# A decoder layer with a state-space mixer: decay rates from DRAM instead of TensorE, another order for the outputs, and keys stored chunk by chunk

## The chip, the cores and the metric

One core of one Trainium2 chip runs the whole program. The metric is device time in microseconds (us), lower is better. The engines are TensorE (PE; its weight loads are PEld), VectorE (DVE), ScalarE (ACT), GpSimd (POOL) and SyncE (SP, which here only issues DMAs).

## What is computed

Four sequences of 512 tokens with 128 channels go through one layer with three parts, each added to the stream and followed by a layer norm:

```
x = layernorm(x + mixer(x))        # state-space recurrence, 32 heads, 32 states, 8 channels a head
x = layernorm(x + cross_attention(x, ctx))     # 154 context rows
x = layernorm(x + experts(x))      # 15 experts, top 3, and a shared one
```

The mixer projects x, convolves over 4 steps, and forms per head a step width dt, a damping kd, and four vectors Bz, Bx, Cz, Cx of 32, each divided by its norm. Then for each token:

```
S = 1 / (1 + dt*kd + dt*dt*A)
z = S * (z - dt*A*s + dt*(Bz * u))
s = s + dt*z + dt*(Bx * u)
y = Cz . z + Cx . s
```

after which `(y + skip*value) * silu(gate)` goes through an output matrix. `A = exp(A_log)` is a constant per head and state.

## The kernel before, in words

A prologue computes for all four sequences what depends only on dt and kd, and stores it to DRAM. Then a loop over the sequences (`nc.Fori`, L692) runs two blocks with a barrier after each: the mixer (L694) and the attention with the experts (L1434). Every engine has its own program, written out by hand in the order in which it is to run, and they meet at semaphores. Nothing is scheduled by a planner.

*Layout of the recurrence.* 512 tokens are 16 chunks of 32 steps. A group is 4 heads on 128 partitions (head by state), a unit is 4 groups. In `NT` and `coef` the tokens lie step by step, the 16 chunks side by side (`by_step`, `lanes`), so that one VectorE instruction takes one step of all chunks. Other tensors lie chunk by chunk (`by_chunk`).

*Prologue (L548 to L687).* VectorE forms the rows `wide_d` (L643) and `wide_c` (L653), `wide_k` and `wide_q` (L644 to L648). `store_rows` (L538) writes them to `scr_coef`, already turned from head by token into step by step order: 64 DMAs of 4 rows with runs of 16 words, 32 on SP's queue and 32 on ScalarE's. `load_coef` (L454) reads them back, each row broadcast to 32 partitions. `next_unit` (L511) is the recurrence of unit 0 for the next sequence; in the prologue all its 32 steps run at L666.

*Mixer block, head.* `rates` (L729) multiplies `wk` (64 rows of dt*kd and dt*dt) by a selection matrix, 8 matmuls with 64 x 512 moving; ScalarE takes the logarithm of one plus that (`log_rates`, L1025) into `winv`. TensorE then projects 32 tiles (`bc`, L733) through a ring of two PSUM banks (`act_ring`), ScalarE squares and copies each (L1033, L1043), and `norm_sums` (L745) adds the squares. VectorE runs the recurrence of unit 1 with the running sums of the logarithms between its steps (`products`, L1219; `log_sums`, L1232), then `inverse_norms` (L1244).

*Groups.* For each of 8 groups: `rn_cast` (L776) spreads the inverse norms, VectorE normalises (L1292) and forms the keys (`keys`, L1308; the last two instructions, L1329 and L1331, write `kappa_sb`), TensorE turns the keys (`kt`, L809: 16 matmuls a half, each with 32 columns of keys as weights and the identity moving), VectorE forms the queries (L1335 to L1353), TensorE multiplies keys by queries chunk by chunk (`attend`, L831) and keys by inputs (`chunk_inputs`, L848), VectorE masks (L1359). SP loads `coef` for the next sequence after group 3 (L710), and the factors `dt_sb` and `dt_last` (L713, L714).

*Tail.* `chain(u, k)` (L1261) is the recurrence over chunks on VectorE, 44 dependent instructions a unit; for unit 0 it runs between the instructions of groups 4 to 7, for unit 1 after group 7. ScalarE spreads its states into block form (`spread`, L1068) and the inputs too (`own_blocks`, L1085, from TensorE's `u_blocks`, L763). `outputs(u, b)` (L864) adds, for 4 chunks, the own inputs (L873) and the states (L877). Then `skipped` and `gated` (L1396, L1407), the output matrix in two halves (`mix`, L1002), two additions (L1423, L1429) and the layer norm.

*Second block.* Attention (L1462 to L1488) and 17 experts; SP loads their weights, then `coef` of unit 1 for the next sequence (L1447). At the end SP stores the result, waits for it, and the loop goes back.

The orders of TensorE, ScalarE and VectorE around the change are at L887 to L1017, L1109 to L1191 and L1367 to L1431. In the profile PEq and "issue" stand for time in which a sequencer, and nothing that the profile shows, held the engine.

## Time and profile before

| what | us |
|---|---|
| median of 3 runs (1345.52 to 1355.63) | 1350.62 |
| the profiled execution | 1357.53 |
| its span, first to last instruction | 1355.9 |

Mean granted TensorE clock in it: 0.774 of 2.4 GHz. Every time in a row below counts from the start of that span. The rows are of the second trip of the loop, from 394.09 to 714.2, unless one says otherwise: the prologue's are before 79.5. A timeline row has start, length, engine, line, operation, what it writes and reads, how many, and in brackets how long its engine was idle before it and what ended that.

### The profile page before, as it was taken

How to read it: one execution, taken by the hardware profiler on the slowest of the kernel's cores; microseconds unless marked ns; L12 is line 12 of the kernel's file. 1: busy time of each engine (PE TensorE's matmuls, PEld its weight loads, DVE VectorE, ACT ScalarE, POOL GpSimd, SP SyncE). 2: the span in 40 equal slices, each digit the busy share in tenths (PEclk: the TensorE clock that was granted, in tenths of full speed). 3: DMA queues.
4: the chain of work that ended last, by engine and by line, in shares of the span. 5: the costliest groups of instructions: out<-in, count | busy, mean ns of one | idle time of the engine just before them, and what ended most of it. 6: DMA issues, size and time to landing. Idle time of an engine off the chain costs nothing. (4 is left out here: it accounts for less than half of the span.)

```text
span 1355.9 us, 41168 instructions
## 1 busy us (share of the span) xinstructions
PE 1057.9 (78%) x17956; PEld 634.3 (47%) x17956; DVE 952.9 (70%) x2337; ACT 547.9 (40%) x1102; POOL 43.5 (3%) x93
## 2 busy tenths in 40 slices
PE   1069987866969997876888999786696999786687
PEld 0023554644633455554553356554463445564454
DVE  5665866866867746885787485785786774787568
ACT  2245542544325541435334544254432554243532
POOL 0000100002000100000200010000200010000020
PEclk7559985856978995665896898686696999677579
DMA  4632103005011113001301111200501101300230
GB/s 121 119 72 62 33 23 68 8 3 163 1 51 47 32 34 73 3 8 61 103 8 59 47 34 38 53 8 3 163 1 51 47 32 34 72 8 4 96 68 8
DMA packets 37955, 65.09 MB, mean 48 GB/s; under 512 B 19585, under 2 KB 27266, under 8 KB 34050
## 3 DMA queue, kind: packets, MB, share of 16 engines
q1 hardware_dynamic: 33538, 62.05, 16.9%
q8 instruction: 146, 2.39, 0.8%
q10 hardware_dynamic: 4224, 0.26, 0.4%
q14 instruction: 47, 0.39, 0.1%
HBM read 59.93 MB, written 2.70 MB: 46 GB/s over the span
## 5 line engine op out<-in xcount | busy, mean ns | idle before, releaser
L843 PE MATMUL bank<-NT,kappa_sb 32*32 32x32 f32 x8192 | 131.4, 230 | 49.2 <-issue 43.8
L843 PEld LDWEIGHTS bank<-NT,kappa_sb 32*32 32x32 f32 x8192 | 123.4, 144 | 81.9 <-issue 69.0
L741 PE MATMUL bank<-vP,wbc_sb 128*128 128x512 f32 x256 | 144.7, 648 | 0.8 <-ACT coef L1023 0.8
L727 PE MATMUL bank<-dX_sb,wsel_sb 64*128 64x512 f32 x64 | 56.4, 1069 | 102.1 <-PEq L689 65.7
L742 PE MATMUL bank<-vP,wbc_sb 128*128 128x512 f32 x256 | 135.6, 612 | 0.0
L507 DVE TENSOR_TENSOR NT<-NT,prod 128x256 f32<-128x256 f32 x279 | 118.5, 425 | 6.7
L499 DVE TENSOR_TENSOR prod<-NT,coef 128x256 f32<-128x256 f32 x279 | 118.0, 423 | 5.6 <-PEq L694 1.3
L1573 ACT ACTIVATE room<-bank,um_sb 128x512 f32<-128x512 f32 x68 | 46.7, 686 | 112.3 <-PE bank L1501 112.3
L818 PE MATMUL bank<-eye_sb,kappa_sb 128*32 128x128 f32 x2048 | 86.9, 323 | 5.6 <-issue 4.9
L727 PEld LDWEIGHTS bank<-dX_sb,wsel_sb 64*128 64x128 f32 x64 | 19.4, 312 | 134.2 <-issue 117.1
L742 PEld LDWEIGHTS bank<-vP,wbc_sb 128*128 128x128 f32 x256 | 50.6, 197 | 65.3 <-issue 65.3
L818 PEld LDWEIGHTS bank<-eye_sb,kappa_sb 128*32 128x32 f32 x2048 | 72.1, 150 | 15.7 <-issue 11.1
L776 PE MATMUL bank<-rn,rn_pick_sb 32*128 32x256 f32 x256 | 68.3, 508 | 9.6 <-DVE rn L1254 8.5
L1529 PEld LDWEIGHTS bank<-NT,room 128*128 128x128 f32 x480 | 62.7, 191 | 27.6 <-issue 26.8
L1501 PE MATMUL bank<-prod,NT 128*128 128x512 f32 x136 | 74.2, 628 | 0.0
L1505 PE MATMUL bank<-prod,NT 128*128 128x512 f32 x136 | 72.9, 619 | 0.0
L741 PEld LDWEIGHTS bank<-vP,wbc_sb 128*128 128x128 f32 x256 | 45.2, 198 | 57.5 <-issue 48.8
L1648 DVE SCALAR_TENSOR_TENSOR room<-bank,room 128x128 f32<-128x128 f32 x240 | 67.5, 344 | 2.5
L1639 DVE SCALAR_TENSOR_TENSOR room<-bank,um_sb,room 128x512 f32<-128x512 f32 x68 | 50.8, 747 | 22.3 <-PE bank L1505 21.5
L1529 PE MATMUL bank<-NT,room 128*128 128x128 f32 x480 | 63.7, 276 | 0.0
L1248 DVE TENSOR_SCALAR rn<-rn 128x512 f32<-128x512 f32 x8 | 3.4, 427 | 83.4 <-ACT rn L1099 83.4
L1091 ACT ACTIVATE room<-bank,own_sb 128x128 f32<-128x128 f32 x128 | 35.0, 375 | 66.5 <-PE bank L767 66.5
(213 smaller groups left out, 1866.4 us busy)
## 6 DMA issues: line engine op xcount, KB each, us to landing
coef<-scr_coef SPq DMA_DIRECT2D x80, 256.0 KB, 7.9
wbc_sb<-in_Wbc SPq DMA_DIRECT2D x32, 512.0 KB, 3.6
NT<-in_fc1T SPq DMA_DIRECT2D x8, 1024.0 KB, 6.4
NT<-in_fc2T SPq DMA_DIRECT2D x4, 896.0 KB, 8.7
vP<-in_xT SPq DMA_DIRECT2D x8, 256.0 KB, 2.8
NT<-in_xT SPq DMA_DIRECT2D x1, 1024.0 KB, 5.0
xres<-in_x SPq DMA_DIRECT2D x4, 256.0 KB, 3.3
out_x<-room SPq DMA_DIRECT2D x4, 256.0 KB, 2.3
```

What stands on the lines that cost most here:

```text
L499: dve.tensor_tensor(step_a, NT[:, 2:4, past].unsqueeze(1).to_broadcast([128, 2, 2, M]), coef[:, :, now].unsqueeze(2).to_broadcast([128, 2, ...
L507: dve.tensor_tensor(NT[:, :, now].rearrange("p (r j) m -> p r j m", r=2), NT[:, 0:2, past].unsqueeze(1).to_broadcast([128, 2, 2, M]), step ...
L727: pe.matmul(P[k % 2][:, :], weights, moving, start=True, stop=True).then_inc(a_full, 1)
L741: pe.matmul(o[:, :], wbc_sb[:, slot, c, 0, :], vP[:, 0, :], start=True, stop=False)
L742: pe.matmul(o[:, :], wbc_sb[:, slot, c, 1, :], vP[:, 1, :], start=False, stop=True).then_inc(a_full, 1)
L776: ins = pe.matmul(bank[:, half * TH:half * TH + TH], weights, moving, start=True, stop=True)
L818: last = pe.matmul(o[32 * c:32 * c + 32, t * 128:t * 128 + 128], kappa[:, :, ch], eye_sb[:, :], start=True, stop=True)
L843: last = pe.matmul(o[r, ch * L:ch * L + L], kappa[r, :], q[r, :], start=(j == 0), stop=(j == 1))
L1501: pe.matmul(P[4 + i % 2][:, :], fc1_sb(e)[:, 128:256], x2T, start=True, stop=True).then_inc(hg_full, 1)
L1505: pe.matmul(P[6 + i % 2][:, :], fc1_sb(e)[:, 0:128], x2T, start=True, stop=True).then_inc(hx_full, 1)
L1529: last = pe.matmul(P[e % 2][:, t * 128:t * 128 + 128], act_a[:, i % 2, t * 128:t * 128 + 128], fc2_sb(e), start=True, stop=True)
L1648: dve.scalar_tensor_tensor(out=acc[:, t, :], in0=P[e % 2][:, t * 128:t * 128 + 128], scalar=comb[:, t, e:e + 1], in1=acc[:, t, :], op0=ALU ...
```

## The change

Seven things change together.

1. *Rates.* `rates` and its selection matrix go. The prologue computes `wide_q = -dt*dt / (1 + dt*kd)` and stores it (`scr_rate`). Four DMAs broadcast it into `winv` (`load_rates`), for the next sequence during the experts. `log_rates` takes the logarithm in place, with A as a scale. The running product of 1/(1 + dt*kd), 31 dependent instructions of 16 columns in the prologue, goes to `scr_decay`, and from there into `dt_sb` and `dt_last`.
2. *Stores.* `store_rows` writes each of the two tensors as one plain DMA. `turn_rows` (DRAM to DRAM, 4 DMAs) puts them step by step; for the first sequence in the prologue, for the next one in the head of a trip, 8 DMAs after the weight loads of groups 1 and 3.
3. *Keys.* L1329 and L1331 write through `by_chunk`, 16 words side by side in time going to places 32 words apart. `kt` is 4 full transposes a half, `attend` reads the keys chunk by chunk.
4. *Outputs.* The own inputs of all chunks are added first (`own_outputs`), `outputs(u, b)` adds only the states. `u_blocks(1)` moves ahead of `outputs(0, ..)`, one block at a time, the casts `fy` behind them, keys and values of the attention behind `outputs(1, 3)`, `mix(0)` between `outputs(1, 1)` and `outputs(1, 2)`.
5. *ScalarE* does `spread(0, 2)`, `spread(0, 3)`, `drain_dx(7)`, `own_blocks(1)` in this order and `scale_coef(0)` only after `spread(1, 0)`; the drains of keys and values come last.
6. *Sum.* Both halves of the mix accumulate in one PSUM bank, and one addition to `xres` is left. The transposes of the second norm wait for one tile each (before L1487).
7. *Loop.* `hint_back_edge=True`.

```diff
-DT_STEPS = 3 + (LOG_TERMS - 1) + 1 + 2 + 4
+DT_PAIRS = 4 + (LOG_TERMS - 1) + 1
+DT_BOTH = DT_PAIRS + 3
+DT_RATES = DT_BOTH + 5
+DT_STEPS = DT_RATES + (L - 1) + 2
...
-    act = [("w", g) for g in range(G)] + bc(0, 20)
+    act = bc(0, 20)
...
+        def turn_rows(queue, slot, k, u):
+
+            plain = scr_rows[bass.ds(slot * 32 + (ROWS * k + 16 * u), 16), :].rearrange("(s h) (t c) -> h s t c", h=HG, c=NC)
+            turned = scr_coef[bass.ds(slot * 16 + (2 * k + u) * HG, HG), :].rearrange("h (t s c) -> h s t c", s=UG, c=NC)
+            for h in range(HG):
+                queue.dma_start(turned[h], plain[h]).then_inc((turned_rows, turned_widths)[k][u], 16)
...
+        def load_rates(sp, slot):
+
+            rows = scr_rate[bass.ds(slot * 32, 32), :].rearrange("(g h) t -> h g t", h=HG)
+            for h in range(HG):
+                sp.dma_start(winv[32 * h:32 * h + 32, :].rearrange("p (g t) -> p g t", g=G),
+                             rows[h].unsqueeze(0).to_broadcast([NS, G, T])).then_inc(rates_loaded, 16)
+
+        def log_rates(act):
+
+            for g in range(G):
+                act.activation(winv[:, g * T:(g + 1) * T], winv[:, g * T:(g + 1) * T], ACT.Ln,
+                               bias=unit_sb[:, :], scale=neg_a[:, g:g + 1]).then_inc(rates_done, 1)
...
+        def store_rows(sp, k):
+
+            sp.wait_ge(dt_steps, (DT_PAIRS, DT_BOTH)[k])
+            sp.dma_start(scr_rows[ROWS * k:ROWS * k + 128, :], (wide_d, wide_c)[k]).then_inc(plain_rows[k], 16)
...
+                store_rows(sp, 0)
+                sp.wait_ge(plain_rows[0], 16)
+                turn_rows(sp, 0, 0, 0)
+                sp.wait_ge(turned_rows[0], 16 * HG)
+                load_coef(sp, 0, 0, 0)
...
+                assert made(dt_steps) == DT_RATES
+                for t in range(1, L):
+                    after()
+                    dve.tensor_tensor(wide_e[:, t * NC:(t + 1) * NC], wide_e[:, t * NC:(t + 1) * NC],
+                                      wide_e[:, (t - 1) * NC:t * NC], ALU.mult).then_inc(dt_steps, one(dt_steps))
...
+                store_rows(act, 1)
+                act.wait_ge(plain_rows[1], 16)
+                turn_rows(act, 0, 1, 0)
+                act.wait_ge(turned_widths[0], 16 * HG)
+                load_coef(act, 0, 0, 1)
+                act.wait_ge(prep_dve, 5)
                 scale_coef(act, 0)
...
-        with nc.Fori(0, B) as b:
+        with nc.Fori(0, B, hint_back_edge=True) as b:
...
+                        if g in (1, 3):
+                            for k in range(2):
+                                turn_rows(sp, b + 1, k, g // 2)
...
-                        kappa = by_step(kappa_sb[:, g % 2, j, :])
-                        for ch in range(NC):
-                            t, c = divmod(ch, CT)
-                            last = pe.matmul(o[32 * c:32 * c + 32, t * 128:t * 128 + 128], kappa[:, :, ch],
-                                             eye_sb[:, :], start=True, stop=True)
+                        for t in range(TT):
+                            last = pe.transpose(o[:, t * 128:t * 128 + 128],
+                                                kappa_sb[:, g % 2, j, t * 128:t * 128 + 128], eye_sb[:, :])
...
-                                kappa = by_step(kappa_sb[:, g % 2, j, :])[:, :, ch]
+                                kappa = kappa_sb[:, g % 2, j, ch * L:ch * L + L]
...
-                    rates()
                     for i in range(16):
                         bc(i)
...
-                    channel_cast(("fy", 0), 64)
-                    channel_cast(("fy", 1), 64)
+                    u_block(1, 0)
+                    u_block(1, 1)
+                    own_outputs(0)
+                    u_block(1, 2)
                     outputs(0, 0)
+                    u_block(1, 3)
                     outputs(0, 1)
                     outputs(0, 2)
                     outputs(0, 3)
-                    u_blocks(1)
+                    channel_cast(("fy", 0), 64)
+                    channel_cast(("fy", 1), 64)
...
-                    keys()
-                    values()
+                    own_outputs(1)
                     outputs(1, 0)
                     outputs(1, 1)
+                    mix(0)
                     outputs(1, 2)
                     outputs(1, 3)
-                    mix()
+                    keys()
+                    mix(1)
+                    values()
...
-                        dve.tensor_tensor(by_step(kappa_sb[:, g % 2, 0, :]), past[:, 1], by_step(here[:, 1, :]),
+                        dve.tensor_tensor(by_chunk(kappa_sb[:, g % 2, 0, :]), past[:, 1], by_step(here[:, 1, :]),
                                           ALU.subtract).then_inc(main_steps, one(main_steps))
...
-                    load_coef(sp, b + 1, 1)
+                    for k in range(2):
+                        load_coef(sp, b + 1, 1, k)
+                    load_rates(sp, b + 1)
```

## Rows read from the trace of the kernel before

**Rows 1.** Timeline of the head of trip 2, and landing of the L703 loads

```profile
394.09 0.41 SPq L697 DMA_DIRECT2D xres<-in_x  x1
...
396.47 80.37 SPq L703 DMA_DIRECT2D wbc_sb<-in_Wbc  x8
...
397.68 14.02 PE L727 MATMUL bank<-dX_sb,wsel_sb 64*128 64x512 f32 x16 [12.27 <-issue]
...
446.89 0.43 DVE L1248 TENSOR_SCALAR rn<-rn 128x512 f32<-128x512 f32 x1 [13.91 <-ACT rn L1099]
...
DMA to landing us min/median/max: 3.2/3.6/6.0
```

**Rows 2.** Windows: busy us of PE, PEld, DVE, ACT, POOL; clock, DMA share, GB/s

```profile
474.00:484.00 10.00, 10.00 (x202) 5.60 (x195) 5.18 (x9) 4.69 (x11) 0.00 (x0) 1.00 0.20 56
...
524.00:534.00 10.00, 4.24 (x124) 2.71 (x123) 3.13 (x5) 0.00 (x0) 0.00 (x0) 0.50 0.81 161
...
554.00:564.00 10.00, 8.34 (x233) 6.16 (x233) 4.45 (x13) 4.03 (x8) 0.00 (x0) 0.50 0.02 3
```

**Rows 3.** Timeline of TensorE in the groups of trip 2

```profile
466.77 0.60 PE L805 MATMUL bank<-eye_sb,um_sb 128*128 128x128 f32 x4
...
477.15 1.11 PE L818 MATMUL bank<-eye_sb,kappa_sb 128*32 128x128 f32 x32
...
529.79 1.23 PE L843 MATMUL bank<-NT,kappa_sb 32*32 32x32 f32 x69 [5.70 <-issue]
...
556.11 1.94 PE L818 MATMUL bank<-eye_sb,kappa_sb 128*32 128x128 f32 x32
...
586.40 2.02 PE L843 MATMUL bank<-NT,kappa_sb 32*32 32x32 f32 x128 [1.54 <-DVE NT L1353]
589.53 2.04 PE L843 MATMUL bank<-NT,kappa_sb 32*32 32x32 f32 x128 [1.12 <-issue]
593.15 1.08 PE L859 MATMUL bank<-um_sb,coef 128*32 128x32 f32 x64 [1.57 <-issue]
```

**Rows 4.** Timeline of TensorE and VectorE in the tail of trip 2

```profile
613.62 0.88 PE L990 MATMUL bank<-ctx_sb,wqkv_sb 128*128 128x154 f32 x2
...
618.77 0.45 PE L873 MATMUL bank<-winv,room 128*32 128x32 f32 x16 [1.94 <-ACT NT L1075]
...
627.22 1.16 PE L1006 MATMUL bank<-wout_sb,prod 128*128 128x128 f32 x8
630.48 2.08 PE L1006 MATMUL bank<-wout_sb,prod 128*128 128x128 f32 x8 [2.11 <-DVE prod L1413]
...
596.38 0.29 DVE L1275 TENSOR_TENSOR moved_sb<-phi,wbc_sb 128x128 f32<-128x128 f32 x1 [3.95 <-ACT NT L1075]
...
628.41 0.69 DVE L1423 TENSOR_TENSOR xres<-xres,bank 128x512 f32<-128x512 f32 x1 [10.77 <-PE bank L1006]
```

**Rows 5.** Timeline of the prologue and of the loop's first instruction on TensorE

```profile
19.35 3.35 DVE L648 RECIPROCAL NT<-NT 128x512 f32<-128x512 f32 x1
...
42.48 0.17 DVE L493 MEMSET NT<- 128x128 f32 x1 [11.28 <-ACT coef L465]
...
75.99 0.59 SPq L597 DMA_DIRECT2D scr_ext<-in_xT  x1
...
79.53 13.99 PE L727 MATMUL bank<-dX_sb,wsel_sb 64*128 64x512 f32 x16 [65.74 <-PEq L689]
```

**Rows 6.** Source L544, the turning stores: ns to issue, min/median/max

```profile
L544 SPq DMA_DIRECT2D scr_coef<-NT x32: 637/664/3732, 18.9 to 67.9; - x32
```

**Rows 7.** Lines by form: busy us, mean ns of one, idle before

```profile
L1329 DVE TENSOR_TENSOR kappa_sb<-prod 128x512 f32<-128x512 f32 x32 | 22.6, 707 | 0.8
...
L431 ACT ACTIVATE vP<-raw_sb 128x512 f32<-128x512 f32 x10 | 10.8, 1133 | 0.0
...
L435 ACT ACTIVATE vT<-raw_sb 128x512 f32<-128x512 f32 x10 | 5.7, 618 | 0.0
```

**Rows 8.** Waits of the whole span: us in total, times, longest

```profile
PE bank L873 <- ACT NT L1075: 17.9, 15, 2.2
```

More of the change, by code:

```diff
@@ L601, in _ @@
[L601 to L602 removed]
+                sp.wait_ge(scratch, 16 * 7)
+                sp.wait_ge(late_loaded, 16 * 16)
+                sp.wait_ge(rates_loaded, 16 * HG)
             @block.gpsimd
@@ L727, in ring_a @@
                         pe.matmul(P[k % 2][:, :], weights, moving, start=True, stop=True).then_inc(a_full, 1)
-                    def rates():
-                        for g in range(G):
-                            ring_a(("w", g), wsel_sb[0:64, g * 128:g * 128 + 128], wk)
                     def bc(i):
@@ L952, in _ @@
                     rn_cast(5, BZ, 1)
-                    u_blocks(0)
+                    for c in range(CT):
+                        u_block(0, c)
                     u_turn(1)
@@ L1421, in _ @@
                     next_unit(dve, 6)
-                    dve.wait_ge(mix_full, 1)
-                    dve.tensor_tensor(xres[:, :, :], xres[:, :, :], P[2][:, :].rearrange("p (t d) -> p t d", t=TT),
-                                      ALU.add).then_inc(ln_steps, one(ln_steps))
                     gated(1)
```

276 lines of the change are left out of this document (136 added, 140 removed).

## The prediction

> **What bounds the kernel now.** I read the timeline of one trip of the batch loop first, then the waits, then the costs by line. All times are us from the start of the profiled span (1355.9; that execution took 1357.53, the median of the runs is 1350.62, so I sum against 1357.53 and subtract the result from the median).
>
> A trip has four stretches. *Head:* SP issues the first load at 394.09, but TensorE starts only at 397.68, after 12.27 without work, and then needs 14.02 for the 16 matmuls of `rates` [rows 1]. The first projection (`bc`) follows at 411.7. VectorE runs its recurrence beside this and then waits 13.91 for the norms that the `bc` feed [rows 1]: here TensorE sets the pace. *Groups:* up to about 507 TensorE is busy 10.00 of 10.00 at full clock (2.4 GHz) [rows 2]. Later it is held by two things: at 586.40 it waits 1.54 for VectorE's last step of the queries, and at 529.79, 589.53 and 593.15 it waits for "issue", nothing that the profile names [rows 3]. Between such waits lie 128 matmuls and as many weight loads, 256 instructions, and start to start they take 3.1 and 3.6 though the matmuls need 2.0 (589.53 less 586.40, 593.15 less 589.53). I read this as the fetch of the next block of instructions. The longest, 5.70, lies in the window with DMA at 0.81 and TensorE busy 4.24 of 10 [rows 2, 3]: the bulk loads of the coefficients delay that fetch. *Tail:* `outputs(1, ..)` starts at 618.77 after waiting for ScalarE, the mix at 627.22, and VectorE waits 10.77 for it, though its other step (`gated(1)`) needed only what was ready at 627.2 [rows 4]. *Experts:* TensorE paced, and hardly touched.
>
> **Prologue.** Before, the recurrence starts at 42.48, held 11.28 by the coefficients, and SP issues its last store at 75.99; the loop starts at 79.5 [rows 5]. The recurrence is 31 steps of 0.92 and a start, 29 us, so it is done at 71.3: SP's 53 DMAs set the end. After, SP and ScalarE together issue 3 plain stores of all rows, 16 turns, and the loads of the first batch. Chain: products ready at 18.2, store lands near 21.5, four turns of 0.7 to 1.0 (the row of such stores [rows 6]) near 27, coefficient loads by 36; the widths on ScalarE's queue some 5 later. VectorE has more to do before its convolution: one more reciprocal of 3.35 [rows 5], a product of 0.7, an addition of 0.4, 31 dependent 16-column products at 0.21 to 0.26 (chain steps like the one at 596.38 take 0.29 for 128 columns [rows 4]) and 0.4 of copies, less 1.5 removed: about +11.5. The convolution ended at 31.2, so it ends near 42.7, as late as the recurrence could start before. It ends at 71.5, all DMAs are in by then, the loop starts at 72.5: **-7.0** (-2 if the coefficients land 5 late, -8 at best).
>
> **Head.** `rates` goes from TensorE. The logarithms (8 of 0.69) stay on ScalarE beside the first `bc`. The first `bc` now waits for its weights, whose DMA is issued at 396.47 and lands after 3.2 to 6.0 [rows 1]; I take 4.6, since four loads start together. Trips 2 to 4: start at +7.0 instead of +17.6: -10.6. In trip 1 SP is prompt (issue 1.2 after the loop start) and `rates` runs from 79.53 for 13.99 [rows 5]: +5.8 instead of +14.0, -8.2. The hint on the back edge can bring SP's second load forward by up to 1.2; I take 0.4, so -11 a trip. Cover: the recurrence has 13.91 of slack, 11 are used, so VectorE is not the bound; two microseconds more would make it so. **-41.2** (8.2 + 3 x 11; -30 to -48).
> The Trainium skill, "Runtime: NRT & Kernel Launch", section on instruction fetch mechanics, says that a taken branch to a target outside the resident pages stalls for a fetch. The 3.6 between SP's start and TensorE's agree [rows 1]. By that rule alone a hint would win 3.6 a trip; the wait for the weights hides it here.
>
> **Turns of the keys.** A group drops 64 matmuls with as many loads and gets 8 transposes. One half costs 1.11 at full clock and 1.94 at half clock (1.2 GHz); four full transposes cost 0.60 at full clock [rows 2, 3], about 1.1 at half. Saved: 1.0 a group at full clock, 1.7 at half. Who uses it: group 0 none (ScalarE still drains the ring), groups 1 and 2 1.0 each, group 3 none (it only arrives earlier at the 5.70 stall, whose end the DMA burst sets), groups 4 and 5 1.7 each, groups 6 and 7 none (VectorE sets 586.40). 5.4 a trip, **-21.6** (-10, if the fetch takes its place, to -36, if each of the eight counts).
> `attend` reads contiguous instead of strided weights; its moving side stays strided, so I count 0.
>
> **Strided writes.** VectorE writes the keys with a step of 32 words, 0.707 each when packed [rows 7]. No row shows a strided write. Above: ScalarE reading SBUF with that step takes 1.133 against 0.618 packed [rows 7], so at most double. Below: no change. I take the nearer row, an SBUF step, and 1.13: +0.43 an instruction, 0.85 a group. Groups 0 to 5 hide it behind TensorE; 6 and 7 do not: +1.7 a trip, **+6.8** (0 to +17).
> The Trainium skill, "SBUF — State Buffer", section on the two sides of SBUF, says that each access that moves to a new 16-byte line pays, and two hits a line are needed for full rate. That speaks against this edit; by it every one of the 16 writes a trip is slower, and the sum is the one above. Without it the sum is 6.8 lower.
>
> **Tail.** TensorE from 593.15 to 613.62 does chunk inputs, casts, `outputs(0)` and the blocks of unit 1 in 20.5, of which 1.3 waits for ScalarE; `outputs(1)` takes 8.45 (618.77 to 627.22), of which some 2.5 are waits (17.9 over four trips [rows 8], 4.5 a trip, less the 1.94 ahead of 618.77). Keys and values move behind; `mix(0)`, up to 2.1, moves ahead of the end of `outputs(1)`. So its end is at 593.15 + 19.2 + 6.0 + 2.1 = 620.4 instead of 627.2. ScalarE must be ready: it reaches `own_blocks(1)` at 596 instead of 609, and the last `spread` ends near 613.5. VectorE: its chain starts 1.6 earlier (it waited for `spread(0,3)`, 596.38 [rows 4]); six recurrence steps (5.5) then fit before 620. Then only `gated(1)` (1.4) and `mix(1)` (2.1) stand before the sum, 3.6 instead of 5.4 (627.2 to 632.6): 6.8 + 1.8 = 8.6 a trip, **-34.4** (-12 to -48). Values and their drain fit beside the layer norm (4.2).
>
> **Rest.** Transposing tile by tile behind the second layer norm hides three of four: -0.7 a trip, **-2.8**. The burst of loads that made the 5.70 stall has two more factor and four more `dt_last` transfers: +0.5 a trip, **+2.0** (0 to +12). 16 turns a trip, DRAM to DRAM, are SP's work in the head: 8 after the second and 8 after the fourth weight load. At 0.7 to 1.0 each [rows 6] that is 8 us, a group of `bc` lasts as long, and its load is one group ahead: 0. 2 MB of rates load among the experts, where no weight is behind them: 0.
> Sum: -7.0 - 41.2 - 21.6 + 6.8 - 34.4 - 2.8 + 2.0 = **-98.2**, 1259.3 for the profiled execution and **1252.4** for the median.
>
> **Rivals.**
> *Fetch takes the place.* The tail and the groups are then bound by a block of 256 instructions every 3.6, and shorter matmuls only lengthen "issue". For it: the issue waits [rows 3]. Against: the turns take 112 instructions a group out as well. Then 3.5 a trip remain of 14: 7.0 + 41.2 + 14 - 6.8 - 2 = 53, **1297**.
> *The clock holds.* In the later groups it is 0.50 [rows 2]. Fewer gaps might keep it at 2.4 GHz; casts and unit blocks, some 16 a trip, would halve: -8 a trip more, 130 in all, **1220**. Against: the small matmuls themselves take the same 2.0 at either clock, and gaps remain.
> *Slower: the turns block the queue.* If a turn from DRAM costs SP's queue what the slowest of such stores cost, 3.73 [rows 6], 8 take 30 where 12 are free before the weight load behind them is missed: 18 lost twice a trip, 144 against 98 won, **1397**. It decides from 3.0 a turn. The median of 0.664 speaks against it.
> *The change does not do what it says:* the first `bc` waits for its load until the place where it started before, and the tail keeps its end, since ScalarE comes to its spreads no earlier. Prologue, turns and the small terms remain, 7 + 21.6 - 6.8 + 2.8 - 2 = 22.6: **1328**. Against: the slowest of 32 such loads needed 6.0 to land [rows 1], and `own_blocks(1)` waited for nothing but TensorE.
>
> **How the numbers follow.** Forecast 0.68, fetch 0.13, clock 0.13, not what it says 0.02, slower 0.04 (a quarter of it near 3.0 a turn, where it cancels). The range leaves out under 2 in 10: from the clock case at 1222 to most of the fetch case at 1294. Beyond 1% either way is what a measurement of this kernel can tell: faster 0.95 (the first three and half of the fourth), within 0.02, slower 0.03.
>
> **What would show it.** TensorE's first instruction of a trip is L741's `bc`, about 7 after SP's first; its idle time before the norms' consumer on VectorE shrinks from 13.91 to about 3. Key writes are at 1.1, or 0.7. The key turn is 0.6 or 1.1 a half. The mix waits for `gated(1)` and no xres add lies between. The prologue ends with VectorE. Wrong it would be if the first `bc` waits for its weights over 9, if "issue" before TensorE's small matmuls grows by over 5 a trip, or if SP's weight loads stand behind turns.

## The result, and the profile after

The changed kernel took 1245.84 us (median of 4 runs, 1240.19 to 1250.01) beside 1353.12 for the kernel before (4 runs, 1345.52 to 1356.31) on the same chip: a ratio of 0.9212, 95% interval 0.9156 to 0.9268, 107 less. The forecast was 1252.4. The profiled execution took 1250.01, its span is 1248.4. The stretches of the spans, before, after and in the experiments further down:

```
us, sums over four trips   to loop   head  norms  groups    tail  2nd block    span
before                       79.66 109.24 190.23  498.30  169.72     308.75  1355.9
after                        74.96  67.68 195.82  479.69  121.64     308.61  1248.4
keys_undone                  75.47  68.02 193.59  496.28  127.97     304.87  1266.2
tail_undone                  75.74  68.68 193.50  475.75  168.61     307.62  1289.9
keys_tail_undone             75.85  68.56 191.91  500.67  173.96     307.25  1318.2
packed_writes                76.70  67.45 199.17  471.88  119.87     304.73  1239.8
outputs_interleaved          75.59  67.09 197.94  479.05  129.98     305.25  1254.9
keys_first                   75.65  67.70 193.48  483.05  125.92     309.30  1255.1
turns_twice                  75.92  67.45 195.46  479.95  120.29     306.43  1245.5
no_hint                      75.33  68.95 196.55  476.34  118.55     307.78  1243.5
paced_loads                  76.31  69.50 198.22  461.00  120.70     305.27  1231.0
head_ready                   75.44  46.73 225.47  484.03  121.34     304.19  1257.2
logs_sooner                  76.02  43.95 195.50  483.94  121.29     306.60  1227.3
all_three                    75.04  50.19 196.56  460.46  121.75     305.40  1209.4
```

I made this table from the starts in the timelines of each profile. "To loop" is the prologue. The head runs from SP's first load of a trip to TensorE's first `norm_sums`, "norms" from there to its first `attend`, the groups to the end of the last `chunk_inputs`, the tail to TensorE's first transpose of the second block, and the second block to SP's next first load. The table shows at once that the gain is 4.7 in the prologue, 41.6 in the heads, 48.1 in the tails and 18.6 in the groups, that 5.6 of it is lost between the first norms and the first `attend`, and that the second block has none. Each row is one execution, and stages scatter without any edit: over the runs whose edit leaves them alone the second block reads 304.2 to 309.3, the stretch behind the norms 193.5 to 198.2, the groups 475.8 to 484.0 and the tail 118.6 to 121.8.

The groups can be read more finely: the time from TensorE's start on one group's `attend` to its start on the next, where column 3, say, runs from group 2 to group 3 and holds the key turns of group 3; "end" runs from the last `attend` to the end of the last `chunk_inputs`. These intervals scatter far less, 1, 2, 6 and 7 by some 0.1 in most trips.

```
us, sums over four trips     1     2     3      4     5     6     7   end
before                    66.2  85.1  57.2  108.0  51.2  50.8  46.1  33.6
after                     63.0  81.8  51.7  109.4  45.5  54.7  48.7  25.0
keys_undone               67.6  85.1  51.4  110.4  51.5  52.2  46.0  32.1
packed_writes             62.8  82.0  51.6  108.3  44.4  52.1  45.9  24.7
paced_loads               62.8  82.0  53.3   88.1  46.7  54.6  48.7  24.8
```

The head of trip 2, in the timeline of the profile after (to set against [rows 1]):

```profile
368.61 0.41 SPq L735 DMA_DIRECT2D xres<-in_x  x1
...
369.62 1.56 SPq L741 DMA_DIRECT2D wbc_sb<-in_Wbc  x2
371.57 7.39 SPq L468 DMA_DIRECT2D scr_coef<-scr_rows  x8
...
374.06 2.07 PE L781 MATMUL bank<-vP,wbc_sb 128*128 128x512 f32 x2 [14.35 <-DMA wbc_sb<-in_Wbc]
...
368.78 0.17 DVE L521 MEMSET NT<- 128x128 f32 x1 [4.84 <-PEq L1720]
...
410.20 0.43 DVE L1294 TENSOR_SCALAR rn<-rn 128x512 f32<-128x512 f32 x1 [7.02 <-ACT rn L1143]
...
369.61 5.75 ACT L493 ACTIVATE winv<-winv,unit_sb,neg_a 128x512 f32<-128x512 f32 x8
...
377.87 0.60 ACT L1077 ACTIVATE kappa_sb<-bank 128x512 f32<-128x512 f32 x1 [1.00 <-PE bank L782]
```

TensorE's first instruction of the trip is a `bc`, 5.45 after SP's first load and released by the weights (it was at +17.54). It runs at half clock at first, 1.9 to 2.1 for two matmuls where full clock gives 1.0, so ScalarE, ready at 376.87, waits 1.00 for it. VectorE still stands 7.02 ahead of the norms (13.91 before). SP's 8 turns take 7.39 between two weight loads.

The groups of trip 2, timeline of TensorE after (to set against [rows 3]):

```profile
442.00 0.66 PE L855 MATMUL bank<-eye_sb,kappa_sb 128*128 128x128 f32 x4
...
487.64 1.45 PE L880 MATMUL bank<-NT,kappa_sb 32*32 32x32 f32 x85 [2.25 <-issue]
...
496.18 0.63 PE L896 MATMUL bank<-um_sb,coef 128*32 128x32 f32 x26 [3.99 <-issue]
496.75 1.97 PE L855 MATMUL bank<-eye_sb,kappa_sb 128*128 128x128 f32 x8
...
547.06 3.16 PE L880 MATMUL bank<-NT,kappa_sb 32*32 32x32 f32 x208 [3.38 <-DVE NT L1399]
```

Half a key turn is four transposes, 0.66 at full clock; both halves are 1.97 at half clock. The stalls for "issue" while the coefficients load are 2.25 and 3.99 now instead of one of 5.70. From one such stall to the next TensorE runs a multiple of 256 matmuls and weight loads, to within 2, in 25 of the 36 cases of this trace, where chance would give one; that bears out the prediction's reading of them as the fetch of the next block. The wait for VectorE's last step of the queries is 3.38 instead of 1.54: the turns are shorter and the writes longer, so VectorE comes later against TensorE. Lines by form, with the price of a write (707 before [rows 7]):

```profile
L1377 DVE TENSOR_TENSOR kappa_sb<-prod 128x512 f32<-128x512 f32 x32 | 36.7, 1146 | 0.0
...
L855 PE MATMUL bank<-eye_sb,kappa_sb 128*128 128x128 f32 x256 | 49.3, 339 | 2.5 <-DVE kappa_sb L1377 2.5
...
L1375 DVE TENSOR_TENSOR kappa_sb<-prod 128x512 f32<-128x512 f32 x32 | 35.1, 1098 | 1.7 <-issue 0.8
```

The tail of trip 2, timeline of TensorE and VectorE after (to set against [rows 4]):

```profile
552.22 0.76 PE L896 MATMUL bank<-um_sb,coef 128*32 128x32 f32 x64
...
554.36 2.36 PE L908 MATMUL bank<-winv,room 128*32 128x32 f32 x128
...
564.45 2.27 PE L815 MATMUL bank<-rn,chan_sb 32*128 32x256 f32 x8
566.66 1.67 PE L908 MATMUL bank<-winv,room 128*32 128x32 f32 x127
...
571.43 2.08 PE L1052 MATMUL bank<-wout_sb,prod 128*128 128x128 f32 x8
573.43 2.07 PE L919 MATMUL bank<-NT 128*32 128x32 f32 x128
575.44 0.53 PE L1036 MATMUL bank<-ctx_sb,wqkv_sb 128*128 128x154 f32 x2
577.03 1.16 PE L1052 MATMUL bank<-wout_sb,prod 128*128 128x128 f32 x8 [1.06 <-DVE prod L1459]
...
582.63 1.09 PE L1508 MATMUL bank<-eye_sb,xres 128*128 128x128 f32 x4 [3.12 <-PEq L732]
...
578.60 0.68 DVE L1471 TENSOR_TENSOR xres<-xres,bank 128x512 f32<-128x512 f32 x1
```

From the start of the last `chunk_inputs` to the end of `outputs(1, 3)` it is 23.2 (552.22 to 575.44), it was 34.1 (593.15 to 627.22). No wait for a spread is left, and between the mix's second half and the norm lies one addition. The prologue after, timeline (to set against [rows 5]):

```profile
28.52 6.42 DVE L685 TENSOR_TENSOR NT<-NT 128x16 f32<-128x16 f32 x31
...
44.63 0.17 DVE L521 MEMSET NT<- 128x128 f32 x1 [4.14 <-DMA coef<-scr_coef]
...
32.81 1.77 ACTq L473 DMA_DIRECT2D coef<-scr_coef  x4
...
33.02 1.73 SPq L473 DMA_DIRECT2D coef<-scr_coef  x4
...
55.33 9.92 SPq L514 DMA_DIRECT2D dt_last<-scr_decay  x8
74.96 0.44 SPq L735 DMA_DIRECT2D xres<-in_x  x1
```

### The profile page after: what moved, and what is told of

Same layout as the page of the kernel before. It is cut to its first block and busy times, and to the rows that moved or that the text cites. A ratio compares the mean times of both kernels' runs of the same rounds, so it can differ in the third digit from the quotient of the medians.

```text
span 1248.4 us, 37835 instructions
## 1 busy us (share of the span) xinstructions
PE 980.5 (79%) x16100; PEld 579.5 (46%) x16100; DVE 981.1 (79%) x2367; ACT 546.0 (44%) x1105; POOL 49.0 (4%) x93
## 5 line engine op out<-in xcount | busy, mean ns | idle before, releaser
L781 PE MATMUL bank<-vP,wbc_sb 128*128 128x512 f32 x256 | 149.2, 666 | 113.4 <-DMA wbc_sb<-in_Wbc 111.4
L880 PE MATMUL bank<-NT,kappa_sb 32*32 32x32 f32 x8192 | 130.5, 229 | 59.7 <-issue 45.6
L880 PEld LDWEIGHTS bank<-NT,kappa_sb 32*32 32x32 f32 x8192 | 120.7, 132 | 96.4 <-issue 75.5
L782 PE MATMUL bank<-vP,wbc_sb 128*128 128x512 f32 x256 | 137.8, 621 | 0.0
L1618 ACT ACTIVATE room<-bank,um_sb 128x512 f32<-128x512 f32 x68 | 46.7, 686 | 112.3 <-PE bank L1546 112.2
L815 PE MATMUL bank<-rn,rn_pick_sb 32*128 32x256 f32 x256 | 77.1, 543 | 9.6 <-DVE rn L1300 8.5
L1287 DVE TENSOR_TENSOR winv<-winv 128x64 f32<-128x64 f32 x248 | 54.6, 220 | 2.7
L815 PEld LDWEIGHTS bank<-rn,rn_pick_sb 32*128 32x128 f32 x256 | 32.7, 233 | 42.4 <-issue 19.5
L855 PE MATMUL bank<-eye_sb,kappa_sb 128*128 128x128 f32 x256 | 49.3, 339 | 2.5 <-DVE kappa_sb L1377 2.5
L1119 ACT ACTIVATE NT<-Xh,own_sb 128x256 f32<-128x256 f32 (+1 forms) x128 | 51.2, 496 | 0.0
L1077 ACT ACTIVATE room<-bank 128x512 f32<-128x512 f32 x40 | 23.9, 597 | 61.5 <-PE bank L782 61.5
```

The lines of the kernel that those rows point to most:

```text
L781: pe.matmul(o[:, :], wbc_sb[:, slot, c, 0, :], vP[:, 0, :], start=True, stop=False)
L782: pe.matmul(o[:, :], wbc_sb[:, slot, c, 1, :], vP[:, 1, :], start=False, stop=True).then_inc(a_full, 1)
L815: ins = pe.matmul(bank[:, half * TH:half * TH + TH], weights, moving, start=True, stop=True)
L880: last = pe.matmul(o[r, ch * L:ch * L + L], kappa[r, :], q[r, :], start=(j == 0), stop=(j == 1))
L1119: act.activation(x_blocks(u, b)[:, (first - SPREAD * b) * 2 * UG:, h, :], Xh[:, first:SPREAD * b + SPREAD].rearrange("p n j g d -> p (n j ...
L1287: dve.tensor_tensor(rates[:, :, t + 1, :], rates[:, :, t + 1, :], rates[:, :, t, :], ALU.add).then_inc(sums_done, one(sums_done))
```

## The experiments

The medians of before beside these runs were 1350.3, 1354.3 and 1355.1, and the interval of one ratio is some 0.5% either way, so differences under 10 between two kernels can't be told by the totals; there the stages of the table have to speak. Differences below are from 1245.8. Taken from the ratios instead they come out within 4 of that, but for keys_undone, one of whose four runs took 1286.3: +31.5 instead of +23.4.

**keys_undone.** Packed writes, 16 small matmuls a half, strided weights in `attend`.

```diff
-by_chunk(kappa_sb[:, g % 2, 0, :])
+by_step(kappa_sb[:, g % 2, 0, :])
...
-for t in range(TT):
-    last = pe.transpose(o[:, t * 128:t * 128 + 128], kappa_sb[:, g % 2, j, t * 128:t * 128 + 128], eye_sb[:, :])
+for ch in range(NC):
+    t, c = divmod(ch, CT)
+    last = pe.matmul(o[32 * c:32 * c + 32, t * 128:t * 128 + 128], kappa[:, :, ch], eye_sb[:, :], start=True, stop=True)
...
-kappa = kappa_sb[:, g % 2, j, ch * L:ch * L + L]
+kappa = by_step(kappa_sb[:, g % 2, j, :])[:, :, ch]
```

> The changed kernel with the keys as before: packed writes by VectorE, 16 small matmuls a half, strided weights in attend. By the prediction's terms (21.6 won by the turns, 6.8 lost by the writes) +14.8, so 1261. By the stage table of the two profiles (groups 18.0 shorter, the stretch ahead of the first attend 5.6 longer) +12.4, but in that the load burst and TensorE's clock are mixed in. Rival, instruction fetch: 112 more instructions a group lengthen the waits for issue as well, +25 or more. Rival, the write eats the gain: within 3 of the changed kernel.

1269.22 (1267.84 to 1286.3), ratio 0.9445, 0.9378 to 0.9513: +23.4, well above the +14.8 of my terms and near the 25 from which the fetch rival starts. The groups are 16.6 longer, the tail 6.3. Summed over all its rows in the view of waits TensorE stood 76.0 for issue instead of 67.2, of it 14.4 inside the key turns, where its matmuls have none in the changed kernel. So fetching is a part of it, 8.8, and the larger part is TensorE's own work: in the groups it is busy for 414.4 instead of 398.9. The turns themselves take 83.4 instead of 49.3, but the casts of the norms and channels and the unit blocks take 136.9 instead of 152.7, at a mean granted clock of 0.80 in the groups instead of 0.75. So the shorter turns give nearly half of what they save back through the clock. `attend` takes the same with strided weights, 131.7 and 130.5, as forecast. Behind the last `attend` there are two stalls for issue instead of one, here in trip 2:

```profile
563.15 1.81 PE L882 MATMUL bank<-NT,kappa_sb 32*32 32x32 f32 x112 [1.58 <-issue]
...
566.50 0.87 PE L898 MATMUL bank<-um_sb,coef 128*32 128x32 f32 x49 [1.18 <-issue]
```

**packed_writes.** Only the writes packed. This kernel leaves out the right order of the keys, so what it computes is not the layer, and it serves for the time alone.

```diff
-by_chunk(kappa_sb[:, g % 2, 0, :])
+by_step(kappa_sb[:, g % 2, 0, :])
-by_chunk(kappa_sb[:, g % 2, 1, :])
+by_step(kappa_sb[:, g % 2, 1, :])
```

> The changed kernel, with only VectorE's two key writes a group packed again (it leaves out the right order of the keys: the eight transposes and attend read them as if they were in chunks). The write then takes 0.70 instead of 1.10 to 1.15. The prediction's term, exposed in two groups of eight: -6.8. From the profile after, where TensorE waits 31.6 for VectorE's last step of the queries instead of 11.9 before and 0.6 more for the first keys: -7 to -15. Rival: hidden everywhere, 0. Rival: all 64 writes on the path, -27.

1236.43, ratio 0.9127 (0.9084 to 0.9171): -9.4, with the groups 7.8 shorter. Lines by form of this run:

```profile
L1377 DVE TENSOR_TENSOR kappa_sb<-prod 128x512 f32<-128x512 f32 x32 | 24.0, 750 | 0.0
...
L1375 DVE TENSOR_TENSOR kappa_sb<-prod 128x512 f32<-128x512 f32 x32 | 23.2, 726 | 1.7 <-issue 0.8
```

A strided write costs 0.37 to 0.40 more, 24.6 of VectorE's time in all, and about a third of it reaches the end. The intervals of this run and of the changed kernel overlap; the sign rests on the groups' stage and on TensorE's waits for the queries, 10.0 in all here and 14.1 in the changed kernel. (The 31.6 and 11.9 of the expectation count each such wait twice, once for the matmul and once for its weight load: it is 14.1 and 5.5.) Of the 7.8 in the groups 5.4 lie in intervals 6 and 7 (54.7 to 52.1, 48.7 to 45.9), 0.65 and 0.7 a trip. Taken with keys_undone, the turns, with the layout of `attend`'s weights, are worth 23.4 + 9.4 = 33 by the totals, not 21.6, with some 10 of doubt either way. By the stages, keys_undone against this run, it is 24.4 in the groups and 8.1 in the tail, and the stretch behind the norms, 193.6 there and 199.2 here, takes 5.6 of that back.

**tail_undone.** The orders of the three engines in the tail as before the change, mix into two banks with two additions. Shown is TensorE's part for unit 1.

```diff
...
-own_outputs(1)
-outputs(1, 0)
-outputs(1, 1)
-mix(0)
-outputs(1, 2)
-outputs(1, 3)
-keys()
-mix(1)
-values()
+keys()
+values()
+outputs(1, 0)
+outputs(1, 1)
+outputs(1, 2)
+outputs(1, 3)
+mix()
...
```

> The changed kernel with the tail's order as before on all three engines (casts, outputs 0, unit blocks, keys, values, outputs 1, mix into two banks with two additions; ScalarE's scaling ahead of its spreads). The prediction's term: +34.4, so 1280. The stage from the last chunk inputs to the second block is 11.7, 13.1, 11.8 and 12.2 shorter in the profile after, 48.7 in all: if the order alone makes all of it, +48.7, so 1294. Rival: part of it comes from TensorE's clock, which the casts behind the chunk inputs had at half and have at full now because of what runs ahead of them; then less than 40.

1291.80, ratio 0.9568 (0.9542 to 0.9593): +46.0, and the tail's stage is 47.0 longer. The order makes all of the stage's gain. Summed in the same way ScalarE holds TensorE for 27.1 (12.9 in the changed kernel) and issue for 79.9 (67.2): the new order removed 14.2 of the one and 12.7 of the other. That is 27 of the 47. In the tail's stage alone issue has 15.3 less and ScalarE 14.3; the rest is 11.2 less of waiting for VectorE's products and for the end of the block, and 8.5 less of TensorE's busy time (108.1 to 99.6), with a mean granted clock of 0.55 here and 0.68 in the changed kernel. So the rival of the clock has 8.5 of the 47 at most.

**keys_tail_undone.** Both together.

> keys_undone and tail_undone together: only the head, the prologue and the small terms of the change are left. With the keys undone alone the tail's stage was 138.3 instead of 125.3 and its casts and blocks ran at half clock; with the tail undone alone it was 172.3. If the two costs are independent: tail 185, in all 1315. If the short turns pay in the tail only because the new order keeps its clock up (the old one ran at 0.50 in any case): tail 172 to 175, as before the change, in all 1301.

1319.68, ratio 0.9748 (0.969 to 0.9807). The keys are worth 27.9 with the old tail (1319.7 to 1291.8) and 23.4 with the new, the tail 50.5 with the old keys and 46.0 with the new. So they add, to within 5, and my idea that the turns pay in the tail only by the clock falls. The expectation counts the tail from the start of the last `chunk_inputs`, with these and a stall in them, and not from their end as the table does. Counted so it is 185.3 here where the one reading said 185 and the other 172 to 175, and 13.0 above tail_undone's 172.3, as keys_undone's 138.2 is 12.9 above the changed kernel's 125.3. In the table's count it is 174.0 with the keys undone and 168.6 without, 5.4 apart, as in the new order (6.3). It also shows what the rest of the change is worth: 33 from before, not the 49 of my terms for it.

**outputs_interleaved.** `own_outputs` gone, its matmuls back between those of the states; unit blocks in one piece ahead.

```diff
+for m in range(UG):
+    last = pe.matmul(o[32 * m:32 * m + 32, :], u_bd(u)[:, c, t, m * 32:m * 32 + 32],
+                     gm(u * UG + m)[:, ch * L:ch * L + L], start=True, stop=(ch == 0))
+for j in range(2 if ch else 0):
...
-u_block(1, 0)
-u_block(1, 1)
-own_outputs(0)
-u_block(1, 2)
+for c in range(CT):
+    u_block(1, c)
 outputs(0, 0)
-u_block(1, 3)
...
-own_outputs(1)
```

> The changed kernel with one part of the tail undone: the matmuls of a chunk's own inputs stand again between those of its states (so each outputs call waits for its spread before it does any of them), the four unit blocks ahead of outputs 0 in one piece. Mix, keys, values and ScalarE's order stay. If the separate pass over own inputs is what fills the waits for ScalarE (17.9 before): +2 to +3 a trip, +8 to +12, so 1255. Rival, ScalarE's order alone removes them: within 3. Rival, the casts and blocks fall to half clock with the rest gone: +20.

1256.93, ratio 0.929 (0.925 to 0.933): +11.1, and +8.3 in the tail, 2.1 a trip. The size is as expected and the reason isn't. TensorE waits for no spread here, as in the changed kernel, so those (9.1 in tail_undone, 17.5 in keys_tail_undone) go without the separate pass, by ScalarE's order or by the place of the unit blocks and casts, which this run keeps; it doesn't tell these two apart. What grows is in the view of waits (us in total, times, longest), here and then in the changed kernel:

```profile
PE bank L914 <- issue: 9.7, 8, 2.2
...
PE bank L806 <- ACT room L1125: 6.7, 8, 1.3
```

```profile
PE bank L919 <- issue: 4.5, 5, 1.8
...
PE bank L806 <- ACT room L1135: 1.6, 4, 0.4
```

5.1 more behind ScalarE's drains of the unit blocks, into whose gaps the changed order puts the own inputs, and 4.9 more for issue (4.5 and 0.3 of L908 in the changed kernel).

**keys_first.** `keys()` and `values()` ahead of `own_outputs(1)`.

> The changed kernel with the key and value products of the context (6 matmuls and 4 small ones, some 2.1 by the rows after) back ahead of the outputs of unit 1. If TensorE paces the tail now: +2 a trip, +8, so 1254. Rival, ScalarE's spreads pace it (as in the 17.9 of waits before) and TensorE has room for them: within 3.

1253.78, ratio 0.9241 (0.919 to 0.9291): +7.9, of which 4.3 in the tail and 3.4 in the groups, which the edit doesn't touch. The total can't tell it from nothing. By the stage it is 1.1 a trip, half of the work that was moved, but 3.2 of the 4.3 lie in the fourth trip. How much of that work fits in a gap stays open.

**no_hint.** `hint_back_edge=True` removed.

> The changed kernel without the hint on the loop's back edge. The term in the prediction: 0.4 a trip, because TensorE waits for its weights in any case; over three back edges +1.2, so 1247. Second reading, from the profile after: VectorE and ScalarE start 2.2 earlier behind the branch (idle 4.84 and 5.73 after, 7.04 and 7.89 before) and SP issues its second load 1.4 sooner; ScalarE's eight logarithms end 0.3 after TensorE's first bank is full, so its drain is as late as its own start: +2 a trip, +6, so 1252, and VectorE starts about 2.4 later behind SP, inside the 7.0 that it waits for the norms. The page's rule alone (the whole start of 3.6 is the fetch): +11, so 1257.

1243.25, ratio 0.9211 (0.9178 to 0.9244): no difference, where the expectation's readings were +1.2, +6 and +11. The timeline of its second trip shows that the hint works on the engines' start:

```profile
363.56 0.41 SPq L735 DMA_DIRECT2D xres<-in_x  x1
364.17 1.70 SPq L737 DMA_DIRECT2D ctx_sb<-in_ctxT  x1
...
365.69 1.28 ACT L493 ACT_TABLE_LOAD   x1 [8.00 <-issue]
...
365.98 0.17 DVE L521 MEMSET NT<- 128x128 f32 x1 [6.93 <-issue]
```

Without it the engines stand 8.00 and 6.93 behind the barrier (5.73 and 4.84 with it) and SP's second load takes 1.70 to issue (0.35). Over the three back edges VectorE's idle time is 21.6 without it and 14.4 with it. But only 0.4 to 1.0 a trip comes to TensorE (heads of 17.3 to 17.9 against 16.9), and that is under what a run can tell: other kernels with the hint have heads of up to 17.7.

**turns_twice.** Every turn of the loop issued twice, the second into another scratch area.

```diff
 turn_rows(sp, b + 1, k, g // 2)
+turn_rows(sp, b + 1, k, g // 2, scr_more)
```

> The changed kernel with every turn of rows in the loop issued a second time, into a second scratch area: 16 more DMAs a trip in SP's queue ahead of the third and fifth weight load. By 0.66 each (profile after) the third load is issued near 386 instead of 383.9 and is needed at 394.6: nothing lost; the fifth is issued near 407 instead of 401.6 and is needed at 409.3: 1 to 3 late a trip, +4 to +12. The prediction's slower rival (a turn from DRAM blocks the queue at up to 3.73): issue costs rise above 1 in this run and it loses over 40.

1247.16, ratio 0.9241 (0.9219 to 0.9263): +1.3, nothing. The slower rival is out by a wide margin: a turn takes 0.66 to issue and none over 0.77, and with twice the DMAs SP's queue still has room.

**paced_loads.** SP waits for each load of coefficients and factors before it issues the next.

```diff
+def pace(sp, sem):
+    if pacing:
+        pacing.append(0)
+        sp.wait_ge(sem, 16 * (len(pacing) - 1))
...
-for k in range(2):
-    load_coef(sp, b + 1, 0, k)
+for h in range(HG):
+    for k in range(2):
+        load_coef(sp, b + 1, 0, k, (h,))
+        sp.wait_ge((coef_loaded, widths_loaded)[k][0], 16 * (h + 1))
```

> The changed kernel with SP waiting for each of the 24 loads of the coefficients and factors before it issues the next (in the groups; nothing needs them before ScalarE's scaling at the tail, some 80 later). If the burst delays the fetch of instructions (trip 2 after: waits for issue of 1.44, 1.48, 2.25 and 3.99 where DMA moves most), these shrink to the 1.0 to 1.5 of the other groups: -3 a trip, -12, so 1234. Rival, a fetch costs the same whatever the DMA engines do: 0. Rival, one by one they land too late for the scaling: more than +5.

1233.01, ratio 0.913 (0.9077 to 0.9183): -12.8, and 18.7 out of the groups. By the table of intervals all of it lies in interval 4, where the coefficients load: 109.4 to 88.1, between 4.8 and 5.9 a trip, and no other interval is more than 1.6 off. In that interval TensorE's waits for issue fall from 25.0 to 7.1 and its busy time from 81.1 to 77.3. Two waits a trip, of 2.2 to 2.6 and of 3.7 to 4.0, became one of 1.2 to 2.2; in trip 2, at the place of the 2.25 in the changed kernel:

```profile
485.70 1.42 PE L895 MATMUL bank<-NT,kappa_sb 32*32 32x32 f32 x85 [1.23 <-issue]
```

The one of 3.99 is gone. Over the whole span the waits for issue fall by 5.0 only, 67.2 to 62.2, since elsewhere they grow, by 6.3 in the tail, which loses 7.0 of busy time at the same time and ends as before. Windows of interval 4 in trip 2, in the changed kernel and then here, and behind them windows of 28 us from about the same place behind SP's first load, 131.4 and 133.8 (busy us of PE, PEld, DVE, ACT, POOL; clock; DMA share; GB/s):

```profile
482.71:510.07 27.36, 20.28 (x353) 11.91 (x353) 19.64 (x36) 7.82 (x24) 0.00 (x0) 0.50 0.47 93
```

```profile
481.78:503.28 21.50, 19.42 (x355) 11.48 (x353) 19.12 (x35) 7.80 (x24) 0.00 (x0) 0.58 0.34 88
```

```profile
500.00:528.00 28.00, 26.24 (x614) 16.02 (x614) 24.55 (x54) 10.74 (x30) 0.00 (x0) 0.53 0.01 3
```

```profile
498.00:526.00 28.00, 22.96 (x687) 15.05 (x684) 25.07 (x54) 12.51 (x33) 0.00 (x0) 0.76 0.17 41
```

The same matmuls of interval 4 wait 5.0 less for issue and are busy 0.9 less. The granted clock behind it is 0.76 instead of 0.53, but intervals 5 and 6, into which the 28 us reach, are no shorter for it (45.5 and 54.7 over the four trips, 46.7 and 54.6 here). So the burst's price is the fetch: 17.9 of the 21.3 in its interval are waits for issue, and 3.8 at most are the clock's.

**head_ready.** The first weights loaded by the block before, four logarithms postponed.

```diff
-for g in range(G):
+for g in range(1, G):
...
+load_first(sp)
...
-log_rates(act)
-act.activation(aside_sb[:, :], floor_sb[:, :], ACT.Sqrt)
+log_rates(act, range(UG))
 for i in range(16):
     drain_bc(i)
+    if i in (4, 6, 8, 10):
+        log_rates(act, (UG + (i - 4) // 2,))
```

> The changed kernel with a shorter head: the first weights are loaded by the second block (and by the prologue), and ScalarE does four of its eight logarithms between the drains of the bc. TensorE then starts when its code is there instead of 5.45 behind SP. My theory, by the profile after: it starts 1.5 to 2 behind SP, ScalarE is ready for the first drain at +4, VectorE still has 7.0 of cover ahead of the norms: -3.5 to -4 a trip, -14 to -16, so 1231. Rival: behind the branch TensorE's code comes 3.6 after SP as before the change: -6. Rival: VectorE or ScalarE is the bound: 0.

1258.42, ratio 0.9313 (0.9263 to 0.9362): +12.6 where I had expected -14. The head is 5.7 to 6.4 shorter in three trips and 2.9 in the fourth, and the stretch behind it 5.8 to 8.3 longer. Its timeline of trip 2:

```profile
370.52 2.06 PE L786 MATMUL bank<-vP,wbc_sb 128*128 128x512 f32 x2 [9.02 <-PEq L1729]
...
413.63 1.22 PE L820 MATMUL bank<-rn,rn_pick_sb 32*128 32x256 f32 x4 [6.93 <-DVE rn L1308]
...
395.55 0.48 DVE L1295 TENSOR_TENSOR winv<-winv 128x64 f32<-128x64 f32 x2 [5.36 <-ACT winv L497]
...
410.44 0.43 DVE L1302 TENSOR_SCALAR rn<-rn 128x512 f32<-128x512 f32 x1
```

TensorE starts 0.13 behind SP in this trip (2.56 in the fourth). But VectorE stands 5.36 for a logarithm that I had put behind the 11th drain, ends its recurrence at 410.44 with nothing to spare (the last bracket is missing: no idle time), and TensorE waits 6.93 for it, 2.1 in the changed kernel. My own edit had used up the cover of 7.02.

**logs_sooner.** The same, the logarithms behind the first four drains.

```diff
-    if i in (4, 6, 8, 10):
-        log_rates(act, (UG + (i - 4) // 2,))
+    if i < UG:
+        log_rates(act, (UG + i,))
```

> head_ready, with the four postponed logarithms behind the first four drains instead of behind the 5th, 7th, 9th and 11th. In head_ready TensorE reached its first sums 6.3 earlier, but VectorE stood 5.4 for the last logarithm inside the recurrence (its 32nd sum) and ended 0.0 ahead of its norms. If that wait ate the gain: VectorE is done at 34.4 behind its start, about level with the norms, and the 5 to 6 a trip come through: -20, so 1226. Rival, a later part of the head has the bound anyway (TensorE's clock, which fell to half behind the wait for the norms' casts): the stage ahead of the first attend stays at 56 and the total over 1245.

1230.48, ratio 0.9082 (0.9032 to 0.9132): -15.4 where I had expected -20, the head 23.7 shorter than the changed kernel's and the stretch behind it as there (195.5). That settles the failure of head_ready.

**all_three.**

The edits of logs_sooner and paced_loads, and in the prologue:

```diff
 sp.wait_ge(turned_rows[1], 16 * HG)
+sp.wait_ge(widths_loaded[0], 16 * HG)
 load_coef(sp, 0, 1, 0)
```

> logs_sooner, paced_loads and, in the prologue, SP's load of the second unit's coefficients held back until the first unit's widths have landed (in the profile after both are in flight together and VectorE waits 4.14 for the widths). They lie in different stages, so they should add: -20, -13 and -3 to -4, so 1209. Rival: a bound behind them (VectorE in the groups, TensorE's clock) takes part of it back: 1220.

1212.83 (6 runs, 1209.86 to 1215.7), ratio 0.8951 (0.8912 to 0.8989): 33 below the changed kernel, faster than both. Two of its three parts pay. The third does not; timeline of its prologue, and the wait at the loop's start:

```profile
40.64 1.74 SPq L473 DMA_DIRECT2D coef<-scr_coef  x4
...
40.71 0.17 DVE L537 MEMSET NT<- 128x128 f32 x1
...
62.70 7.45 SPq L529 DMA_DIRECT2D dt_last<-scr_decay  x8
```

```profile
DVE NT L537 <- PEq L745: 5.4, 1, 5.4
```

VectorE starts its recurrence 3.9 earlier and then stands 5.4 for the barrier: SP's last loads, pushed back by the same wait, now end the prologue, at 75.0 as before.

## Point by point against the prediction

*What bounds.* TensorE in the head, TensorE and fetches in the groups, ScalarE's spreads and the order in the tail: the stages with the gain are the ones named, and the experts gave none. That the total came out within 7 of the forecast owes a good deal to errors that cancelled, as follows.

*Prologue, -7.0; it was -4.7.* The end of the convolution was forecast at 42.7 and was at 40.5: the 31 small products took 6.42, 0.207 each. But the recurrence started at 44.63, held 4.14 by the widths. The step that failed is "coefficient loads by 36; the widths on ScalarE's queue some 5 later": ScalarE's load of the widths (32.81) and SP's load of the next unit (33.02) go at the same time, 2 MB together, and VectorE is released 11.8 after the first of them. With SP's load held back in all_three it wasn't held at all and started at 40.71. My -2 was for such a case.

*Head, -41.2; the stage gave -41.6.* Two errors cancelled. `bc` starts at +5.5 and not at +7, and then three pairs of its matmuls run at half clock where two did, so that of the 12.1 by which it starts sooner 11.2 are left at the first `norm_sums`. The cover of VectorE was 7.02 and not 3: it starts 2.4 earlier behind SP than before, and the 1.80 that it waited for a logarithm before is gone. The Trainium skill, "Runtime: NRT & Kernel Launch", section on instruction fetch mechanics, has a taken branch wait for a fetch when its target isn't among the pages at hand: the idle times of no_hint agree in sign, 2.1 to 2.3 an engine, and its heads show 0.4 to 1.0 of it, my 0.4 being the low end.

*Turns, -21.6; about -33 by the totals.* The price of a turn held (0.66 and 1.97 in the rows against 0.60 and 1.1 a half), and so, in the main, did "who uses it". keys_undone against packed_writes, a trip: 1.2 and 0.8 for groups 1 and 2 (1.0 each forecast; without one odd trip the first has 0.8, too), 0 for group 3, 0.5 and 1.8 for groups 4 and 5 (1.7 each), 0 for groups 6 and 7. Together that is 17 and not 21.6. What the sum left out lies behind the last `attend`: 7.4 from there to the end of the groups, where one of two stalls for issue goes (10.9 to 5.3), and 8.1 in the tail. So the term was missing at the place where only the instruction stream is shorter, not at a group, and at group 4 it was too large. That it is fetching which pays in the tail isn't shown: issue has 2.3 less there, TensorE's busy time 8.5 less (102.1 to 93.6, clock 0.65 to 0.74), and the wait for the block's end 3.1 more. My upper bound had a slip, too: eight groups at 1.0 and 1.7 make 43, not 36.

*Strided writes, +6.8; +9.4 by the totals, +7.8 in the groups.* The duration was right, 1.10 and 1.15 for 1.13, and so was the rule beside it in the Trainium skill, "SBUF — State Buffer", section on the two sides of SBUF: the trace agrees with 0.73 to 0.75 packed in packed_writes. The place was right as well: groups 6 and 7 pay 0.65 and 0.7 a trip, 0.85 each forecast. TensorE waits for the first keys too (0.85 at 424.14, 2.5 in all against 0.5), but the stretch in which it does is no shorter in packed_writes (199.2 to 195.8).

*Tail, -34.4; -46 to -50.* The mechanism held and the size didn't. I took "its end is at 593.15 + 19.2 + 6.0 + 2.1", 27.3 behind the last chunk inputs; it was 23.2. The terms that were too large are the 19.2 and the 6.0, in which I had counted the unit blocks' waits and the issue waits on as before: own inputs put between the unit blocks fill the former (outputs_interleaved, 2.1 a trip with its part of issue), and the whole new order has 12.7 less of the latter (tail_undone; 15.3 in the tail's stage). Not in the sum at all was TensorE's busy time, 8.5 less. The 1.8 for the addition came out as 2.3 (9.4 to 7.1 from the end of the outputs to the second block).

*Small terms.* The transposes of the second norm: 0.64 in trip 2 (from VectorE's last normalisation to the router's first matmul, 1.86 before, 1.22 after), 0.7 forecast, though the second block as a whole shows nothing of it. The burst: keys_tail_undone has its groups 2.4 longer than before, +2.0 forecast. The turns in SP's queue: 0.

*Where the rest went.* Prologue, head and small terms should have made 49, and keys_tail_undone has 33 (38 by its span). By the table the prologue is 3.2 short and the second block 1.3; the old order's tail came out 4.2 longer than before the change and the stretch behind the norms 1.7. In that longer old tail TensorE is busy for 2.7 more (clock 0.60 before, 0.55 there) and waits 2.2 more for issue; why, I can't say. The 5.6 that the changed kernel loses behind the norms are 3.0 of busy time (clock 0.97 before, 0.94 after), 1.8 of waits for VectorE and 0.8 for ScalarE, not much more than that stretch scatters.

*Rivals.* "Fetch takes the place": outside the head TensorE's waits for issue fell from 82.8 to 67.2, they didn't grow. "The clock holds": the mean is 0.782 against 0.774, and the stretch behind the burst still has 0.53; and the casts and unit blocks, which this rival wanted halved, took 152.7 instead of 138.8. In the tail it rose from 0.60 to 0.68, in the groups it fell from 0.78 to 0.75. So the clock didn't hold. "The turns block the queue": turns_twice. "Not what it says": the first `bc` moved and the tail's end too.

So the total was near by luck as well: a tail and keys (turns less writes) that were 20 to 25 too small stood beside a rest that was 11 to 16 too large.

## What to carry to other kernels

When an engine is given back time ahead of a shared point, ask at once for the cover of every other engine there: 7.02 of slack was spent by one postponed logarithm (head_ready), and 4.14 of wait in the prologue only moved the end to SP. Where a change takes instructions out of a stream that stalls for its fetch, look behind the loop in which they stood: the groups used the shorter turns nearly as I had counted, and 15.5 of 32.5 came behind the last of them. And ask what the gaps that a shorter step leaves do to the clock: of 34.1 saved in the turns 15.8 went back in the casts and unit blocks. Where bulk loads have time to spare, let their queue wait for each one: it cost nothing here and gave 1%.

## What the runs showed of the hardware

A burst of DMA slows the instruction stream: with the loads one at a time TensorE's waits for issue fell from 25.0 to 7.1 in the interval of the loads. These waits come at multiples of 256 instructions of TensorE, to within 2, in 25 of 36 cases. 128 matmuls of 32x32 take the same 2.0 to 2.1 at either level of the clock. With the hint, TensorE may still come late behind the back edge. In all_three, where nothing else holds it, its first instruction stands 0.13 behind SP's in trip 3, and 3.06 and 3.71 behind in trips 2 and 4 (timeline):

```profile
358.40 2.06 PE L802 MATMUL bank<-vP,wbc_sb 128*128 128x512 f32 x2 [11.98 <-issue]
...
639.25 2.07 PE L802 MATMUL bank<-vP,wbc_sb 128*128 128x512 f32 x2 [9.00 <-PEq L1745]
```

In logs_sooner all three back edges look like the second row, in head_ready two, and the third has 2.56. What decides between the two I haven't found; it makes 6.5 of all_three's time.
